# The norm of q moved into the scale of the maxima, and the head's biases spread by TensorE

**Profile.** One profiled execution on the slowest core, in us unless ns is written; L12 is line 12 of the kernel. 1 busy time (PEld: TensorE's weight loads), 2 busy tenths in 40 slices (PEclk: granted clock), 3 DMA queues, 4 the chain that ended last, 5 costly groups with the idle time before them and its releaser, 6 DMA issues.

```text
span 390.6 us, 10580 instructions; the slowest of 8 cores (385.6 to 390.9 us)
## 1 busy us (share of the span) xinstructions
PE 376.3 (96%) x4028; PEld 318.8 (82%) x4028; DVE 298.6 (76%) x1013; ACT 276.2 (71%) x736; POOL 276.5 (71%) x294
## 2 busy tenths in 40 slices
PE   8799999999999999999999999999999999999897
PEld 4465767878877887889978999788889989989896
DVE  3269999999999997779676558789697897763724
ACT  1154655788756976899788597687787978986532
POOL 5116598999588788899928648789799889276620
PEclk9699999999999999999999999999999999999999
DMA  6882121020030030402010202201200000011100
GB/s 152 229 239 69 55 56 55 9 81 15 3 85 18 15 92 16 164 16 76 7 57 15 70 0 74 87 15 27 81 13 8 17 8 16 8 23 36 49 27 27
DMA packets 20994, 20.57 MB, mean 53 GB/s; under 512 B 4920, under 2 KB 17104, under 8 KB 20688
## 3 DMA queue, kind: packets, MB, share of 16 engines
q1 hardware_dynamic: 20944, 19.90, 18.4%
HBM read 15.70 MB, written 1.05 MB: 43 GB/s over the span
## 4 chain that ended last, share of the span: by engine, by line
PE 53%; DVE 18%; ACT 17%; DMA 4%; issue 4%; POOL 2%; SPq 1%; ACTq 0%; POOLq 0%; DVEq 0%
PE bank L631 11%; PE bank L873 10%; PE bank L638 6%; PE bank L623 5%; PE bank L887 5%; PE bank L816 4%; ACT probs L1029 3%; PE bank L836 3%; DVE sm L1210 3%; ACT vring L904 3%; DMA xs<-X 2%; PE bank L847 2%; PE bank L722 2%; DVE sums L1278 2%; DVE WA L1351 1%
## 5 line engine op out<-in xcount | busy, mean ns | idle before, releaser
L1467 POOL TENSOR_TENSOR probs<-probs,share_of 128x384 f32<-128x384 f32 x64 | 52.5, 831 | 25.5 <-DVE share_of L1303 25.1
L1029 ACT ACTIVATE probs<-probs,negmax 128x192 f32<-128x192 f32 x128 | 56.8, 449 | 8.4 <-DVE negmax L1294 8.1
L1455 POOL TENSOR_TENSOR rnorm<-clamped,HALF 128x8 f32<-128x8 f32 x32 | 53.3, 1668 | 11.9 <-DVE clamped L1281 11.5
L873 PE MATMUL bank<-zT_high,W_high 128*128 128x256 f32 x176 | 50.9, 289 | 0.7 <-DVE oT_low L1318 0.3
L873 PE MATMUL bank<-zT_high,W_low 128*128 128x256 f32 x176 | 49.8, 283 | 0.0
L873 PE MATMUL bank<-zT_low,W_high 128*128 128x256 f32 x176 | 49.8, 283 | 0.0
L631 PE MATMUL bank<-WKQV_high,xT_high 128*128 128x512 f32 x96 | 41.5, 433 | 1.3 <-DVE negmax L1294 0.9
L1294 DVE CUSTOM_DVE_ANT_0 probs<-bank,MASK 128x192 f32<-128x192 f32 x128 | 39.2, 352 | 2.3 <-issue 2.2
L631 PE MATMUL bank<-WKQV_high,xT_low 128*128 128x512 f32 x96 | 37.9, 395 | 0.0
L631 PE MATMUL bank<-WKQV_low,xT_high 128*128 128x512 f32 x96 | 37.8, 394 | 0.0
L873 PEld LDWEIGHTS bank<-zT_high,W_high 128*128 128x128 f32 x176 | 33.6, 191 | 2.1 <-issue 0.6
(11 more groups left out here) (180 smaller groups left out, 1203.8 us busy)
## 6 DMA issues: line engine op xcount, KB each, us to landing
staged<-in_w SPq DMA_DIRECT2D x6, 640.0 KB
staged<-in_wqkv SPq DMA_DIRECT2D x6, 512.0 KB
ROT<-in_rotary SPq DMA_DIRECT2D x2, 1024.0 KB, 8.6
vcross<-vring SPq DMA_DIRECT2D x32, 64.0 KB, 2.4
X<-in_x SPq DMA_DIRECT2D x8, 128.0 KB, 8.9
staged<-in_wo SPq DMA_DIRECT2D x8, 128.0 KB
out_x<-X SPq DMA_DIRECT2D x8, 128.0 KB, 1.8
xs<-X SPq DMA_DIRECT2D x16, 56.0 KB, 1.9
```

What stands on the lines that cost most here:

```text
L873: mm = nc.tensor.matmul(held(pair, key)[:, k * 2 * P:(k + 1) * 2 * P], W1[a][:, c, at:at + P], zT[b][:, c], start=(c == 0 and i == 0), sto ...
L1029: ins = nc.scalar.activation(rows, rows, ACT.Exp, scale=-1.0, bias=negmax[:, h:h + 1], accum_out=den[:, h:h + 1])
L1455: G.tensor_tensor(rnorm[q][:], clamped[q][:], HALF[:].to_broadcast((P, LH)), ALU.pow).then_inc(done[f"root_{key}"], 1)
L1467: G.tensor_tensor(pr[b][:], pr[b][:], share_of[:, h:h + 3:2].unsqueeze(2).to_broadcast((P, 2, BAND)), ALU.mult).then_inc(done[f"share{b}"], 1)
```

**Old kernel.**

| what | value |
|---|---|
| median of 3 runs | 391.8 us (391.59 to 392.89) |
| the profiled execution, its own time | 393.47 us |
| its span, slowest core | 390.6 us (cores 385.6 to 390.9) |
| TensorE busy (matmuls) | 376.3 us, 96% |
| VectorE busy | 298.6 us, 76% |
| ScalarE busy | 276.2 us, 71% |
| GpSimd busy | 276.5 us, 71% |
| chain that ended last | TensorE 53%, VectorE 18%, ScalarE 17%, DMA 4%, GpSimd 2% |

**Computes.**

```python
def l2norm(t):
    return t / jnp.clip(jnp.linalg.norm(t, axis=-1, keepdims=True), 1e-12)
...
# head: phi(x @ W.T + bias) for q and k, x @ W.T + bias for v, 16 heads of 16
qp = _phi(proj(Wq, bq)); kp = _phi(proj(Wk, bk)); v = proj(Wv, bv)
...
# each of the 2 layers: 8 heads of 64, window 128
q = l2norm(q) * qs
k = l2norm(k) * ksc
q, k = rotary_xpos(q, k)
bq = q.reshape(b, h, w, WINDOW, d) * QK_SCALE      # 8.0
sim = jnp.einsum('bhwid,bhwjd->bhwij', bq, bk)
sim = jnp.where(mask, -jnp.finfo(sim.dtype).max, sim)
attn = jax.nn.softmax(sim, axis=-1)
out = jnp.einsum('bhwij,bhwjd->bhwid', attn, bv)
```

**Modification.** q is no longer scaled. `turn_q` transposes it as soon as it is rotated; its norm, kept in two buffers, is the scale of the maxima's instruction (before, the constant -1). The sign goes into the column of q's factors, and the mask's sign is turned. The biases are loaded as one row onto one partition, spread over 128 partitions by two matmuls with a row of ones, and copied from PSUM by ScalarE. The sequences of all engines and the table of banks are new throughout.

```diff
-MASKED = -1e30
+MASKED = 1e30
...
             load(crow[:], cT, c_loaded)
+            load(BA[0:1], ba, bias_loaded)
             load_x(0)
...
             load(WA[:, :, 0:2 * D], wa_chunks[:, :, 0:2 * D], first_loaded)
-            load(BA[:], broadcast(ba), bias_loaded)
             load(WA[:, :, 2 * D:3 * D], wa_chunks[:, :, 2 * D:3 * D], then_loaded)
...
+            pe.wait_ge(bias_loaded, 16)
+            nc.tensor.matmul(bank[BANKS // 2][:], ONES[:], BA[0:1, 0:2 * D], start=True, stop=True)
+            nc.tensor.matmul(bank[BANKS // 2 + 1][:, 0:D], ONES[:], BA[0:1, 2 * D:], start=True, stop=True).then_inc(columns_full, 1)
             pe.wait_ge(act_made, 1)
...
             pe.wait_ge(ident_loaded, 16)
+            pe.wait_ge(act_made, 2)
...
             def turn_q(tile):
-                after(pe, done["scale_q"], tile)
+                after(pe, done["add_q"], tile)
...
             nc.scalar.activation(srow[:], crow[:], ACT.Silu).then_inc(act_made, 1)
+            act.wait_ge(columns_full, 1)
+            copy(BA[:, 0:2 * D], bank[BANKS // 2][:])
+            copy(BA[:, 2 * D:], bank[BANKS // 2 + 1][:, 0:D]).then_inc(act_made, 1)
...
                 seen = MASK[:, 1 if tile.t == 0 else 0]
+                after(dve, done["root_q"], tile)
                 for k, h in enumerate(heads_of(b)):
-                    ins = V.tensor_tensor_reduce(pr[b][:, k], held(tile, f"sim{b}")[:, k * BAND:(k + 1) * BAND], seen[:, k * WINDOW:k * WINDOW + BAND], -1.0, LARGE,
+                    ins = V.tensor_tensor_reduce(pr[b][:, k], held(tile, f"sim{b}")[:, k * BAND:(k + 1) * BAND], seen[:, k * WINDOW:k * WINDOW + BAND],
+                                                 rnorm_q[tile.n % 2][:, h:h + 1], LARGE,
                                                  ALU.add, ALU.min, negmax[:, h:h + 1])
...
+                    G.tensor_tensor(scales[:, :, 0], scales[:, :, 0], MINUS[:].unsqueeze(2).to_broadcast((P, DEPTH, LD)), ALU.mult).then_inc(factors_ready, 1)
+                    pool.wait_ge(factors_ready, 1)
...
-                after(pool, done[f"scale_{key}"], tile, back=1)
-                G.tensor_tensor(rnorm[q][:], clamped[q][:], HALF[:].to_broadcast((P, LH)), ALU.pow).then_inc(done[f"root_{key}"], 1)
+                if q == 1:
+                    after(pool, done["scale_k"], tile, back=1)
+                elif tile.n > 1:
+                    for step in latest("DVE", MAXIMA, tile.n - 2):
+                        after(pool, done[step], tile, back=2)
+                to = rnorm[1] if q == 1 else rnorm_q[tile.n % 2]
+                G.tensor_tensor(to[:], clamped[q][:], HALF[:].to_broadcast((P, LH)), ALU.pow).then_inc(done[f"root_{key}"], 1)
```

More of the change, by code:

```diff
@@ L190 @@
            "add_q", "summed_q", "sum_q", "max0", "max1", "max2", "max3", "invert0", "invert1", "invert2", "invert3", "add_o",
-           "moments", "meanvar", "variance", "norm", "f_gate0", "f_gate1", "f_gate2", "add_f", "add_k", "root_k", "scale_k", "root_q", "scale_q",
+           "moments", "meanvar", "variance", "norm", "f_gate0", "f_gate1", "f_gate2", "add_f", "add_k", "root_k", "scale_k", "root_q",
            "share0", "share1", "share2", "share3", "offset", "root_x", "add_b2", "added",
@@ L216 @@
 WEIGH = ["weigh"]
+MAXIMA = [f"max{b}" for b in range(PAIRS)]
 WIDEN = [f"f_widen{g}" for g in range(HC // 2)]
@@ L319, in adaln_block @@
         ZERO = sb("ZERO", [P, P])
+        ONES = sb("ONES", [1, P])
         MINUS = sb("MINUS", [P, 1])
@@ L344, in adaln_block @@
         sums, clamped, rnorm = several(2, "sums", [P, LH]), several(2, "clamped", [P, LH]), several(2, "rnorm", [P, LH])
+        rnorm_q = several(2, "rnorm_q", [P, LH])
         kring = sb("kring", [P, PAIRS, KEYS + 1, P])
@@ L642, in halves @@
                 return [t[:, c * P:(c + 1) * P] for c in range(KC)]
-            pe.wait_ge(consts_ready, 1)
+            pe.wait_ge(consts_ready, 2)
             for k in range(BANKS // 2, BANKS):
@@ L994, in hid_high @@
                     if pair.n == 0:
-                        act.wait_ge(act_made, 2)
+                        act.wait_ge(act_made, 3)
                     ins = copy(hid[0][0:LAST, HC - 1], gated_hid[0:LAST, HC - 1])
@@ L1094, in _ @@
             V = nc.vector
+            V.memset(ONES[:], 1.0).then_inc(consts_ready, 1)
             V.memset(ZERO[:], 0.0).then_inc(consts_ready, 1)
@@ L1104, in a_columns @@
                 if tile.n == 0:
-                    dve.wait_ge(columns_full, 1)
+                    dve.wait_ge(columns_full, 2)
                     V.tensor_copy(modT[:, 0:KC], bank[BANKS - 1][:, 0:KC]).then_inc(columns_ready, 1)
@@ L1163, in a_bias @@
                 if tile.n == 0:
-                    dve.wait_ge(bias_loaded, 16)
+                    dve.wait_ge(act_made, 2)
                 after(dve, filled["aqk"], tile)
@@ L1251, in rotate @@
                 if tile.t == 0:
-                    dve.wait_ge(factors_ready, 4 * (tile.l + 1))
+                    dve.wait_ge(factors_ready, 4 * (tile.l + 1) + 1)
                 got = held(tile, key)[:]
@@ L1500, in _ @@
                      "a_scale_wo": a_scale_wo,
-                     "add_k": add_k, "root_k": partial(root, 1), "root_q": partial(root, 0), "scale_k": partial(scale, 1), "scale_q": partial(scale, 0),
+                     "add_k": add_k, "root_k": partial(root, 1), "root_q": partial(root, 0), "scale_k": partial(scale, 1),
                      "root_x": root_x, "add_b2": add_b2, "w_scale": w_scale}
```

**Predicted.** Loads were taken to bound the first 20 us, VectorE 60 to 80 us, and TensorE from 80 us with VectorE close behind. 391.8 - 1.4 (biases) - 1.0 (q's path) = 389.4 us, range 385.5 to 393.0 us.

**Outcome.** Slower: a run takes 1.1% more time than it did.

The changed kernel takes 396.06 us (median of 4 runs, 395.03 to 397.37) against 391.69 us before: a ratio of 1.0107, with a 95% interval of 1.0069 to 1.0145. It is 1.1% slower, about 4.4 us.

A forecast was written before the change was run, and what follows sets the result against it.

The forecast's parts named there:

- The sum of 391.8 - 1.4 - 1.0 us: Whole kernel: 1.4 us gained at the loads and 1.0 us on q's path, giving 389.4 us.
- That way to be slower: Maxima wait for q's norm's power, late on GpSimd; exposed on a quarter of 16 tiles, 6.7 us; chance of slower 0.19.
- That the maxima keep their length with a scale from a column: VectorE's maxima: 128 instructions of 352 ns, taken to keep their length when the scale comes from a column.
- That the smaller bias load gives 1.4 us, and that they last: First 20 us: 393 KB less loaded ahead of the block diagonal; 1.4 us gained, lasting as VectorE's full stretch begins earlier.
- That q's path gives 1.0 us as GpSimd's scaling goes: Between q's rotation and transposes: 1.06 us less, gained where TensorE idles; 1.0 us over the tiles; GpSimd loses 16.9 us.

**Why the prediction was wrong.**

The forecast was 389.4 us, a gain of 2.4 us; measured were 396.06 us. **The main cause is a collision of two instructions at 290 us, which the new sequences bring about.** GpSimd's subtraction of the last weight piece (3.45 us) starts 0.46 us ahead of a subtraction on VectorE, which then takes 3.54 us in place of 0.68; TensorE starves for 3.0 us, and on three of the eight cores, the slowest among them, its clock falls behind the gap. A single wait that lets VectorE go first brought the ratio to the kernel before from 1.0107 to 0.9993 (0.9964 to 1.0021), with everything else of the change left in. Both parts of the change in the old sequences, without the collision, had a ratio of 1.0002; the same kernel with two neighbours of GpSimd's sequence exchanged, which plants the collision again, had 1.0108 (1.0078 to 1.0138).

- *The sum of 391.8 - 1.4 - 1.0 us.* This is the step that failed. It added up what the two parts remove, and took the new order of all engines as neutral; for its harm it named only the power of q's norm, exposed ahead of the maxima. That way to be slower was put at 396 us, and that the measured time lies there is luck: in the changed kernel the trace puts no wait of VectorE down to that power (at most one of 0.4 us, at about 320 us, ends just behind it), and with the one wait added, which leaves the power as it is, the loss is gone. The harm came from a pair of instructions that the change doesn't touch, and whose order hung on 0.58 us in the kernel before.
- *That the maxima keep their length with a scale from a column.* Wrong: 413 ns in place of 352, so 7.6 us more of VectorE. With the column alone in the kernel before, the ratio was 1.0040 (1.0013 to 1.0067), about 1.6 us. It is a second, smaller loss. The median core then lags by 2.5 us at the last tile, of which 0.6 us are there before the first maximum and about 1 us more comes up by the end of the head, where VectorE is the limit.
- *That the smaller bias load gives 1.4 us, and that they last.* Half of it came at first: the first addition of a bias starts at 16.3 us in place of 17.0 (median core). It did not last: the normalisation of the fourth tile starts at 31.5 us, before at 31.4. In the changed kernel the chain that ended last runs mostly over VectorE's instructions from about 28 us, and that chain starts no earlier than before. TensorE's clock, which the forecast left out, is a likely part of it: between 10 and 20 us it falls on all 8 cores (means of 0.66 to 0.83), in the kernel before on three (0.66 to 0.86). With both parts of the change in the old sequences the normalisation of the fourth tile starts at 29.2 us on the one core whose clock stayed at 1.00, at 30.3 and 30.4 us on two with 0.83, and at 32.3 to 33.1 us on five with 0.66 to 0.70. The sequences of the start are new too, and how much each takes back was not tried.
- *That q's path gives 1.0 us as GpSimd's scaling goes.* GpSimd was relieved as said, by 15.9 us in busy time. Both parts in the old sequences give a ratio of 1.0002, where the column alone gives 1.0040; so the rest of the change seems to earn about 0.4%, 1.5 us, and to pay it out again for the column. The two intervals just overlap, and how that 1.5 us divides between biases and scaling was not measured.
- *TensorE's clock* had no term at all. From the start of the stalled instruction to the end, the five cores whose clock stayed at 1.00 took 100.0 to 101.6 us, and the three on which it fell 103.0 to 104.8 us (two of them with a second fall at about 373 us); the slowest core, which is the time, was one of the three. In the kernel before, and in the three runs in which that instruction kept its length, no core's clock fell between 21 and 380 us.

**What to carry to other kernels.**

When a change comes with a new order of the engines, look first for an instruction that takes several times its group's usual length, and at what GpSimd does in that moment: a VectorE instruction with two SBUF inputs held up by a long GpSimd one shows as busy time (here 3.54 us in place of 0.68), not as a wait. Long side work on GpSimd (here 3.5 us of weight preparation) can be tied by one wait behind the short VectorE instruction that TensorE needs; it cost 1.24 us of idle GpSimd and gave about 4.5 us by the two ratios. Before an operand turns from a constant into a column, price one such instruction and multiply by its count.

**What was not expected of the hardware.**

A scale read from a column made the maxima's instruction 61 ns longer (352 to 413 ns for 128x192 values), with nothing else changed. A gap of 3.0 us on TensorE was followed by a lower granted clock on three of eight cores only, though all had the same gap; with the scale set back to a constant, and a gap of 3.1 us, on all eight; with the collision planted in the old sequences, and a gap of 1.9 us, on six. In that last run it cost those six about as much again as the gap itself, about 2 us each.
